# Four edits to a fused graph-network kernel: the table stage's transfers and statistics, two norms in one calculation, ranks over two stages, and the order of VectorE's work in attention

### What is the reference?

```python
x = x + L0_gnn(layernorm(x), src, dst)        # attention over 50000 edges, sorted by dst, 8 heads
#   h = layernorm(layernorm(x)) * g + b; q, k, v = split(h @ Wqkv + bqkv)
#   scores = sum(q[src] * k[dst]) per head; softmax over the edges of each dst
#   agg = segment_sum(v[src] * softmax, dst); then layernorm, feed-forward, residuals
x = x + L0_ffn(layernorm(x))                  # 16 experts, top 2 for each row
x = x + L1_gnn(layernorm(x), edge_index)      # two graph convolutions over the same edges
x = x + L1_ffn(layernorm(x))                  # graph attention over 32768 edges, 4 experts
```

### What was edited?

- Table stage: the loads of x and of the previous edges are issued on ScalarE's queue, VectorE takes x's 25 statistics (`bn_stats`) there, and the clearing is issued as the last transfer, behind the flag rows' landing. The strided load of 512 single elements becomes four loads of whole rows.
- `double_norm`, ahead of the histogram, computes both norms' scale and shift from x's statistics; the two `row_stats` stages and the buffer T0 go, and the projection reads x.
- Attention: tile numbers are loaded every four steps; VectorE's reduction comes before the first addition in one step of four, the lowering of scores comes behind reduction and first addition, and `hot0` is made earlier. GpSimd clears the sums in the projection stage.
- Rank steps: 40 in `first_feed`, 24 in `send_rows`. Edge scatters: 10 turns in `slot_experts`, 6 in the first `count_sums`.

```diff
+def double_norm(nc, parts, rstd0, shift0, rstd, shift):
...
+                link(v.tensor_scalar(c[:], c[:], 1.0 / D, None, ALU.mult))
+                v.tensor_scalar(b[:], c[:], EPS, None, ALU.add).then_inc(var_ready, 1)
+                v.wait_ge(root_ready, 1)
+                link(v.reciprocal(rstd0[:], b[:]))
+                link(v.tensor_tensor(c[:], c[:], rstd0[:], ALU.mult))
+                link(v.tensor_tensor(c[:], c[:], rstd0[:], ALU.mult))
+                v.tensor_scalar(again[:], c[:], EPS, None, ALU.add).then_inc(var_ready, 1)
+                link(v.scalar_tensor_tensor(out=shift0[:], in0=a[:], scalar=-0.5, in1=rstd0[:], op0=ALU.mult, op1=ALU.mult))
+                v.wait_ge(root_ready, 2)
+                link(v.reciprocal(again[:], again[:]))
+                link(v.tensor_tensor(rstd[:], rstd0[:], again[:], ALU.mult))
+                link(v.tensor_tensor(shift[:], shift0[:], again[:], ALU.mult))
...
@@ pair_tables @@
+                for t in range(NT):
+                    v.wait_ge(x_in, 32)
+                    v.bn_stats(out=parts[:, t, :], in_=X0[:, t, :]).then_inc(taken, 1)
+                v.wait_ge(prev_in, 64)
+                link(v.tensor_copy(before[:], prev[:, :, 0]))
...
-                act.wait_ge(blank, 1)
-                for b, (low, count) in enumerate(((1, P - 1), (0, P), (0, P), (0, E_TILES - 3 * P))):
-                    at = (b * P + low - 1) * P
-                    act.dma_start(last_i[low:low + count, b:b + 1],
-                                  dst[at:at + count * P].rearrange("(t l) -> t l", l=P)[:, P - 1:P],
-                                  allow_slow_non_contiguous=True).then_inc(last_in, 16)
+                act.wait_ge(blank, 2)
+                act.wait_ge(loaded, 96)
+                spread_rows(act, X0, table_rows(x), x_in)
+                act.dma_start(prev[1:P, 0, :], dst[P - 1:P * P - 1].rearrange("(t l) -> t l", l=P)).then_inc(prev_in, 16)
+                act.dma_start(prev[:, 1:3, :], dst[P * P - 1:3 * P * P - 1].rearrange("(b t l) -> t b l", b=2, l=P)).then_inc(prev_in, 16)
+                act.dma_start(prev[0:rest, 3, :], dst[full - 1:full + rest * P - 1].rearrange("(t l) -> t l", l=P)).then_inc(prev_in, 16)
+                act.dma_start(prev[rest:rest + 1, 3, 0:tail], dst[E - tail - 1:E - 1].rearrange("(t l) -> t l", t=1)).then_inc(prev_in, 16)
...
-                pieces = BLOCK_CELLS * COL_BLOCKS // (1000 * P)
-                act.dma_start(cells.counts.rearrange("(p r c) o -> p r (c o)", p=P, c=1000),
-                              zeros[:].bitcast(BF16).unsqueeze(1).to_broadcast([P, pieces, 1000])).then_inc(cells_cleared, 16)
                 act.wait_ge(flagged, 2)
                 nc.scalar.mul(flags16[0:PR].rearrange("p b k l -> p k b l"), flags[0:PR], -BIG).then_inc(act_link, 1)
                 act.wait_ge(act_link, 5)
                 act.dma_start(cs.flag_rows_t.ap().rearrange("(b r) x -> r b x", b=4), flags16[0:PR].rearrange("p b k l -> p b (k l)"))\
                    .then_inc(stored, 16)
                 act.wait_ge(stored, 48)
+                pieces = BLOCK_CELLS * COL_BLOCKS // (1000 * P)
+                act.dma_start(cells.counts.rearrange("(p r c) o -> p r (c o)", p=P, c=1000),
+                              zeros[:].bitcast(BF16).unsqueeze(1).to_broadcast([P, pieces, 1000])).then_inc(cells_cleared, 16)
+                act.wait_ge(x_in, 32)
+                act.wait_ge(taken, NT)
...
@@ RunningMax @@
-    def make_ratio(self, v, c):
-        cs, eye = self.cs, self.cs.ident[0:H, 0:H]
+    def mark_first(self, v, c):
+        cs = self.cs
         if c:
             v.wait_ge(self.extra_in, c)
         self.link(v.tensor_scalar(self.hot0[:], cs.count_row[0:H, 0:TN], cs.first_local[:, c:c + 1], None, ALU.is_equal), early=True)
+
+    def make_ratio(self, v, c):
+        eye = self.cs.ident[0:H, 0:H]
...
@@ attend_edges @@
+                    if n % RING == 0:
+                        pe.load(regs, cs.tile_of[0:1, n * PB:n * PB + TURN])
+                        kept[n // RING] = [pe.snap(regs[u], min_val=0, max_val=NT - 1) for u in range(0, TURN, 2)]
                     for u in range(PB):
-                        ins = pe.matmul(kd[n % 2][:, u * D:(u + 1) * D], hotT[:, n % RING, u * P:(u + 1) * P], K[:, tiles[u], :], start=True, stop=True)
+                        tile = kept[n // RING][(n % RING * PB + u) // 2]
...
-                v.memset(acc[:], 0.0).then_inc(cleared, 1)
...
-                    if h == 0:
-                        v.load(regs, cs.tile_of[0:1, m * PB:(m + 1) * PB])
-                        kept[m] = [v.snap(r, min_val=0, max_val=NT - 1) for r in regs]
+                    if m % RING == 0 and h == 0:
+                        v.load(regs, cs.tile_of[0:1, m * PB:m * PB + TURN])
+                        kept[m // RING] = [v.snap(regs[u], min_val=0, max_val=NT - 1) for u in range(0, TURN, 2)]
...
+                    late = chunk_of(n, 3) is not None
+                    if m >= 1 and not late:
+                        add(m - 1, 0)
+                    if n < G:
+                        reduce(n)
+                    if m >= 1 and late:
+                        add(m - 1, 0)
                     if at[2] is not None:
                         peak.lower_scores(v, at[2])
                     if m >= 1:
-                        add(m - 1, 0)
-                    if n < G:
-                        reduce(n)
-                    if m >= 1:
                         add(m - 1, 1)
+                    if at[2] is not None:
+                        peak.mark_first(v, at[2])
...
@@ send_rows @@
+        ranks = Ranks(ph, nc, cs, es, edge_index, first)
+        LEFT = es.tiles // PB - first
         with nc.Block() as block:
+            @block.tensor
+            def _(pe):
+                ranks.start_tensor(pe)
+                for n in range(LEFT):
+                    ranks.tensor(pe, n)
+
+            @block.scalar
+            def _(act):
+                ranks.start_scalar(act)
+                for n in range(LEFT):
+                    ranks.scalar(act, n)
+
             @block.gpsimd
             def _(g):
                 for t in range(NT):
                     if t >= 5:
                         sp.wait_ge(sent[t % 5], t // 5 * 32)
                     sp.dma_start(ring[:, t % 5, :], rows[t * TN:(t + 1) * TN, :]).then_inc(row_in[t % 5], 16)
+                    for n in range(LEFT * t // NT, LEFT * (t + 1) // NT):
+                        ranks.load(sp, n)
...
+                ranks.start_vector(v)
+                for n in range(LEFT):
+                    ranks.compare(v, n)
+                    ranks.place(v, n)
                 v.tensor_tensor(X[:], X[:], beta.unsqueeze(1).to_broadcast([TN, NT, D]), ALU.add).then_inc(beta_added, 1)
                 v.wait_ge(beta_added, 1)
+                ranks.end_vector(v, LEFT)
...
@@ build @@
-                    X0, T0 = sb("X0", [TN, NT, D], c=pro), sb("T0", [TN, NT, D], c=pro)
-                    start_loads(nc, [(X0[:], table_rows(a["x"]))], x_in)
-                    pair_tables(nc, g1, cells, a["src"], a["dst"], zeros, cells_cleared)
+                    X0 = sb("X0", [TN, NT, D], c=pro)
+                    pair_tables(nc, g1, cells, a["src"], a["dst"], zeros, cells_cleared, a["x"], X0, parts)
+                    double_norm(nc, parts, rstd0, shift0, rstd, shift)
                     histogram(nc, cs, a["L1_ffn_edge_index"], es, cells, cells_cleared, 0, 20, (0, 44))
-                    wait_loads(nc, x_in, 1)
                     start_loads(nc, [(x_slots.rearrange("(t p) d -> p t d", p=P), zeros[:, 0:D].unsqueeze(1).to_broadcast([P, X_TILES, D]))],
                                 slots_filled)
-                    row_stats(nc, "st0", X0, rstd0, shift0, parts)
-                    row_stats(nc, "st1", T0, rstd, shift, parts, source=X0, norm=(rstd0, shift0))
...
+                    def first_counts(g):
+                        g.memset(sums[:], 0.0).then_inc(sums_cleared, 1)
+                        send_counts(g, cells, 44, 80)
+                        g.wait_ge(sums_cleared, 1)
...
-                           a["L0_gnn_W_out"].rearrange("(e f) d -> e f d", e=2), parts, es, a["L1_ffn_edge_index"], (0, E2 // P // PB),
+                           a["L0_gnn_W_out"].rearrange("(e f) d -> e f d", e=2), parts, es, a["L1_ffn_edge_index"], (0, 40),
...
-                             up_in, down_in, es, sorted_edges, 14)
+                             up_in, down_in, es, sorted_edges, 10)
...
-                           [a[f"L1_gnn_{k}"] for k in ("b1", "g1", "be1")], XT1, edges=(es, sorted_edges, 14, es.turns))
+                           [a[f"L1_gnn_{k}"] for k in ("b1", "g1", "be1")], XT1, edges=(es, sorted_edges, 10, es.turns))
```

More of the change, by code:

```diff
@@ L81, in chain, with row_stats @@
     return link
-def row_stats(nc, name, X, rstd, shift, parts, taken_before=False, source=None, norm=None):
+def row_stats(nc, name, X, rstd, shift, parts, taken_before=False):
```

(61 more changed lines are left out.)

31 lines of the change are left out of this document (15 added, 16 removed).

### What does the profiler show before the change?

One profiled execution on the slowest core, in us unless ns is written; L12 is line 12 of the kernel. 1 busy time (PEld: TensorE's weight loads), 2 busy tenths in 40 slices (PEclk: granted clock), 3 DMA queues, 4 the chain that ended last, 5 costly groups with the idle time before them and its releaser, 6 DMA issues. The chain is left out here.

```text
span 3330.7 us, 42638 instructions
## 1 busy us (share of the span) xinstructions
PE 2174.0 (65%) x9941; PEld 1529.8 (46%) x9942; DVE 1667.3 (50%) x4648; ACT 1164.3 (35%) x3457; POOL 1570.4 (47%) x1761
## 2 busy tenths in 40 slices
PE   0128676777776159995319993069798689999340
PEld 0115455555554036664306662044534568887230
DVE  3367688888887656675402220461462311111674
ACT  0251666776675125543103331120100144443210
POOL 0244666666663377772277676641000166775000
PEclk9999789888998569997559996589798689999555
DMA  4742777777775222224543332435440044544008
GB/s 151 269 140 84 229 203 207 212 203 199 213 212 120 42 61 74 74 74 137 165 111 86 90 91 55 90 124 169 148 153 23 7 103 98 101 87 73 16 1 192
DMA packets 283795, 407.03 MB, mean 122 GB/s; under 512 B 68604, under 2 KB 206514, under 8 KB 283362
## 3 DMA queue, kind: packets, MB, share of 16 engines
q1 hardware_dynamic: 158791, 211.17, 21.8%
q0 software_dynamic: 79152, 135.14, 17.4%
q10 hardware_dynamic: 45675, 58.68, 5.4%
HBM read 327.42 MB, written 77.31 MB: 122 GB/s over the span
## 5 line engine op out<-in xcount | busy, mean ns | idle before, releaser
L1327 POOL DMA_INDIRECT att_ring<-qv_rows,g_src_of x448 | 436.3, 974 | 274.7 <-DVE att_wv L1468 117.3
L466 POOL DMA_INDIRECT counts<-cell_count,cell_at x391 | 398.1, 1018 | 226.1 <-issue 114.3
L1418 PE MATMUL att_part<-att_wv,att_hot 128*125 128x265 f32 x896 | 278.0, 462 | 194.3 <-DVE att_wv L1468 143.7
L1130 POOL DMA_INDIRECT gscore_ring<-g_rows,gscore_idx x288 | 272.6, 946 | 121.9 <-issue 81.0
L1418 PEld LDWEIGHTS att_part<-att_wv,att_hot 128*125 128x125 f32 x896 | 186.6, 219 | 261.2 <-issue 185.7
L1108 POOL DMA_INDIRECT sorted_edges<-slot_payload,slot_at x224 | 215.7, 963 | 99.2 <-issue 54.7
L1406 PE MATMUL att_kd<-K,att_hotT 125*128 x896 | 246.9, 424 | 19.1 <-ACT att_hotT L1362 11.5
L1406 PEld LDWEIGHTS att_kd<-K,att_hotT 125*128 125x128 f32 x896 | 187.5, 218 | 58.6 <-issue 26.8
L1899 PE MATMUL le_yp<-le_W,le_hidden 128*125 128x256 f32 x800 | 194.1, 389 | 9.2 <-DVE le_stage L1934 9.2
L1887 PE MATMUL le_hp<-UT,le_W 128*128 128x313 f32 (+1 forms) x640 | 185.2, 433 | 2.4 <-DMA le_W<-in_L_ffn_W 2.4
L1934 DVE TENSOR_TENSOR le_stage<-le_yp,le_B 125x256 f32<-125x256 f32 x100 | 42.3, 424 | 247.1 <-PE le_yp L1899 246.9
(11 more groups left out here) (568 smaller groups left out, 4716.1 us busy)
## 6 DMA issues: line engine op xcount, KB each, us to landing
sum_ring<-counts SPq DMA_DIRECT2D x70, 625.0 KB
counts<-zeros ACTq DMA_DIRECT2D x1, 25000.0 KB, 72.9
gscore_Lb<-g_local_rows SPq DMA_DIRECT2D x72, 250.0 KB
ff_r_rows<-in_L_ffn_edge_index SPq DMA_DIRECT2D x64, 256.0 KB
att_Lb<-g_local_rows SPq DMA_DIRECT2D x112, 125.0 KB
att_c_rows<-key_rows SPq DMA_DIRECT2D x50, 256.0 KB
y_parts<-le_stage SPq DMA_DIRECT2D x100, 125.0 KB
last_Y<-y_parts SPq DMA_DIRECT2D x20, 600.0 KB
```

The lines of the kernel that those rows point to most:

```text
L466: g.indirect_dma_start(out=cells.counts, out_offset=bass.IndirectOffsetOnAxis(ap=cells.cell[:, k:k + 1], axis=0), in_=cells.count[:, k:k + ...
L1130: g.indirect_dma_start(out=ring[:, k, :], out_offset=None, in_=table, in_offset=bass.IndirectOffsetOnAxis(ap=idx[:, h, k:k + 1], axis=0)). ...
L1327: g.indirect_dma_start(out=ring[:, s, u, :], out_offset=None, in_=qv_dram, in_offset=bass.IndirectOffsetOnAxis(ap=cs.src_of[:, k:k + 1], a ...
L1418: ins = pe.matmul(part[k % 3][:, 0:C], hot[:, m % 3, u, :], wv[:, m % 2, u, :], start=u % 2 == 0, stop=u % 2 == 1)
```

### What were the times without the change?

| what | us |
|---|---|
| median of three runs (lowest, highest) | 3323.42 (3320.19, 3336.75) |
| the profiled execution's own time, its span | 3332.45, 3330.7 |
| clearing `counts<-zeros` issued at, landed after | 62.8, 72.9 |
| store of the flag rows (`L834`), issued at, its queue held for | 67.59, 58.49 |
| load of x for `finish_attention` issued at | 1098.85 |
| gathers of attention: first, last | 339.45, 1045.28 |
| POOL: 448 gathers, mean of one; usual gap between two | 0.974; 0.30 |
| VectorE in 1215 to 1553 (feed-forward with all ranks) | 233.6 busy of 338 |
| of that stage's rank steps (64): comparing L1076, picking L1084, one-hots L863 and L864, places L1089 | 91.7 + 20.3, 58.2 + 20.9, 16.8 + 44.5, 10.5 |
| of the same rank steps on TensorE: L1032, L1017, L1007 | 73.7, 36.8, 25.6 |
| TensorE, 1641 to 1733 (`send_rows`) | 0.0 busy, granted clock 0.50 |
| GpSimd, 1641 to 1733: 50 scatters of rows | 62.3 busy |
| VectorE in `slot_experts`, last instruction | about 2027.9 |
| first count sums: first scatter of edges, last of 32; next stage's first load | 2213.9, 2262.6; 2362.8 |

### What happened to the run time?

Change in run time: -3.7%.

The kernel takes 3205.16 us (median of four, 3202.85 to 3216.11) against 3326.38 us of the kernel before in the same comparison: ratio 0.9633, 95% interval 0.9611 to 0.9655, about 121 us less. The profiled execution has a span of 3201.1 us against 3330.7.

The account below looks back on a forecast made before the run. Stages run one after another, so savings were summed by stage, VectorE pacing attention and GpSimd's count writes limiting feed-forward: 25 + 45 + 28 - 28 + 33 - 5 = 98 us off 3323, predicting 3225 us, range 3190 to 3265.

Parts of the forecast that it names:

- sending rows: Sending-rows stage: 24 more rank steps at about 4.2 us on VectorE plus 7 us for beta, 110 to 120 against 92: 28 us lost.
- slots: Slots stage: scatters ended some 35 us behind VectorE's last work; with 160 instead of 224 they end first: 33 us saved.
- front: Table and norms: moving the clearing brings nothing by itself; two norm stages between 215 and 242 us go, 25 us net saved.
- Feed-forward: Feed-forward stage: 24 fewer rank steps take 51 us from TensorE, but 241 count writes need 307 of 338 us: 28 us saved.
- count sums: First count sums: 96 scatters at 6.2 us per four take about 149 us of a stage of 147: 5 us lost.
- Attention: Attention stage: reordering and rarer tile loads address 73 us of VectorE's waits; other engines' near pace leaves 45 us saved.
- The slower way: Attention loses 20 us as later lowering holds back ScalarE, low-clock rank steps in sending rows cost 80, count sums 30: 3367 us.

### Why was the prediction right, and where its terms were off?

The forecast was 3225 us (3190 to 3265), 98 us less; the kernel takes 3205.16 us, 121 us less by the ratio of 0.9633. Summed over the stages, all that was gained beyond the forecast is one term, the 25 us by which sending rows was forecast too dear; the misses of the other terms (slots 6 us better, front 8 us worse) cancel.

**The main cause.** The time went in three places. The largest is the split of the rank steps and edge scatters: alone it took the kernel before from 3330.70 to 3264.43 us (ratio 0.9811, about 63 us). Attention's edits alone took it to 3289.31 us (0.9893, about 36 us). The rest is the front: two norm stages replaced by one short calculation that runs while the clearing is under way. It was not run alone. By subtraction some 23 us are left for it, with an uncertainty of about 20 us from the three intervals; by the start of attention's first load it is 17.3 us, and 9 to 21 us over all seven traces with the new front. The stages are separated by barriers, and each stage's length changed only in the kernels that change it, within the spread of single executions.

**Feed-forward, forecast 28 us, measured 29.9.** Right, for the reason given: with 24 rank steps fewer the stage is held by GpSimd's 241 count writes. They need 1.27 us each, 307 us, and ran from 1152 to 1462 us; before they also waited 29.1 us for counts from ScalarE. That this is the floor was shown by moving eight more rank steps out: the stage stayed at 331.7 us and the kernel became about 28 us slower.

**Slots, forecast 33 us, measured 39.0.** Right: GpSimd's last scatter came at 2065.0 us, behind VectorE's last work at 2027.9; with 160 scatters instead of 224 it came 58 us ahead of VectorE's. The count sums lost 5.7 us (forecast 5), since 96 scatters there last as long as the stage.

**Sending rows, forecast 28 us lost, measured 2.6: the term that was most wrong.** The step that failed is the price of "about 4.2 us" for a rank step on VectorE, added up from the busy times of its groups. The stage's timeline shows 3.15 us from one step to the next (start us, us):

```profile
1574.84 0.26 DVE L901 TENSOR_TENSOR send_r_hotA<-count_row,sort_a 128x100 bf16<-128x100 f32 x1
1575.01 0.67 DVE L902 TENSOR_TENSOR send_r_hotB<-count_row,sort_b 128x500 bf16<-128x500 f32 x1
1575.60 0.35 DVE L1121 SCALAR_TENSOR_TENSOR send_r_same<-send_r_rows,sort_lanes,sort_earlier 128x128 f32<-128x128 int32 x1
1575.87 0.08 DVE L1121 DVE_READ_ACCUMULATOR send_r_same<-send_r_rows,sort_lanes,sort_earlier 128x1 f32 x1
1575.87 0.48 DVE L1121 SCALAR_TENSOR_TENSOR send_r_same<-send_r_rows,sort_lanes,sort_earlier 128x256 f32<-128x256 int32 x1
...
1577.99 0.26 DVE L901 TENSOR_TENSOR send_r_hotA<-count_row,sort_a 128x100 bf16<-128x100 f32 x1
```

An instruction starts before the recorded end of the one ahead of it (1575.01 while the first lasts until 1575.10), and the reading of an accumulator at 1575.87 starts at the same time as the next comparison. Summed durations overcount a dense VectorE by a third here (4.2 against 3.15). The rows of the kernel before already said so: the seven groups of its 64 rank steps add up to 262.9 us, more than the 233.6 us for which VectorE was busy at all in that stage. Correctly priced, 24 steps and beta are 24 x 3.15 + 6.8 = 82 us. With some 6 us until the first comparison, at 1559.8 us, that is the measured 88.5, hardly more than the 85.9 us that the stage took for GpSimd's scatters alone. With 32 steps the sum is 108 us, and the stage took 113.1. The other side of the term was off as well: the 92 us it compared with begin some 6 us ahead of the stage's first load.

**Attention, forecast 45 us, measured 44.7 in one execution and about 36 for the edits alone.** The hit on 44.7 is in part luck: another execution of the old attention took 748.6 us instead of 760.1, and with it the gain is near 33. The reasoning behind the total was right only in part. It took three waits of VectorE, 73 us together (for the factor of the sums and for the lowering of the scores, both behind TensorE, and the issue waits at the loads of tile numbers), and held the gain down because the other engines were close to the same pace. That waits do not add is what the runs show, stronger than it was said. Attention took 748.6 and 760.1 us before; 712.4 with rare tile loads alone, 724.4 with the new order alone, 715.4 with both. The rare loads alone give all of the gain, the new order alone gives 24 to 36 us, and the order gives nothing on top of the rare loads. The next limit was named rightly and sized too low: 605 us for GpSimd's 476 issues. In the kernel after they take some 650 us, because its gathers last 1.07 us on the mean instead of 0.97, and GpSimd waits only 18 us for VectorE; why they last longer was not isolated. Nor is GpSimd alone at the limit: with a quarter of the gathers left out attention was still 703.0 us, while GpSimd waited 208 us for VectorE. When one wait is removed another grows: for TensorE's products with the old order (33.4 and 32.2 us), for gathers with the new one (26.2 us). Which round trip holds those 703 us was not isolated.

**Front, forecast 25 us, measured 17.3 up to attention's first load.** The mechanism was right in the main: the clearing's place does not matter, shown by issuing it first again (3206.81 us), and the two norms are what left the path: from the start of the last count write to the load of the bias row it was 34.0 us and is 6.3. The term was over-sized by what follows them: the projection stage takes 10.6 us longer. The filling of the experts' slots, issued at 214 us, used to run under the norms; now it runs beside the loads of biases and weights. VectorE starts on the bias row 11.7 us after that load's issue instead of 6.0, and waits 13.2 us for the norm's affine rows at the start of the projection, against 8.2 before: together about the 10.6 us. That the filling does this is argued from their coming together; no run moved it.

One reading in the term was wrong without harm. The count writes of the kernel before did not wait for the clearing: it landed at 135.7 us, and the first write, at 146.15, waited for ScalarE's first counts. In the kernel after the clearing is issued at 63.2 us instead of 62.8 but runs beside the histogram's loads of rows. It takes 90.6 us to land instead of 72.9, so that now the first write does wait for it and comes at 154 us. The Trainium skill (Trainium Kernel Development and Optimization, Key Constraints) says that transfers issued by several engines run on the same 16 DMA engines and interleave; the trace agrees, 90.6 against 72.9 us. The 44 writes themselves, 1.27 us apart instead of 1.46 on the mean, made up for the later start: the last begins at 208.92 us against 209.07.

**The slower way** that was named, ScalarE held back by a later lowering, did not come: VectorE's wait for ScalarE in weighing was 0.3 us, and ScalarE's own wait for the lowered scores fell from 173.7 to 145.0 us. Rank steps in sending rows did run at the low level of TensorE's clock (0.50 granted), but VectorE set their pace: it was busy for 39.55 of 40 us there.

### What carries over to other kernels?

Where stages end at barriers, look up in each which engine ends last and move work from it into a stage where that engine idles; stop where the next engine takes over, as GpSimd's writes did here. Price work that moves by the distance between two starts in the timeline, not by adding busy times; where groups add up to more than the engine's busy time, they overlap. And do not add the waits of one engine: in a loop with several engines at nearly the same pace, removing either of two waits may give all that removing both gives.

### What did the runs show of the hardware that had not been expected?

- Loading tile numbers into registers in each step showed as issue waits of VectorE of up to 0.8 us, 24.8 us in attention before. With VectorE's loads in every step again and nothing else changed, attention was 8 us longer than in the kernel after; TensorE's loads put back beside them added nothing (724.4 against 723.7 us).
- In sending rows TensorE was recorded busy for 37.4 of 40 us while its granted clock stayed at 0.50, the 1.2 GHz level, whereas the same rank steps between the feed-forward products ran at 0.89 on the mean. (Windows of the kernel after: us, busy of each engine, granted clock, DMA share, GB/s.)

```profile
1560.00:1600.00 40.00, 37.39 (x193) 29.35 (x193) 39.55 (x245) 11.74 (x37) 32.08 (x27) 0.50 0.71 210
...
1151.00:1485.00 334.00, 259.60 (x1367) 193.81 (x1367) 160.46 (x848) 153.32 (x570) 236.42 (x241) 0.89 0.28 80
```

- GpSimd's gathers in attention had a mean of 0.95 to 0.98 us in the kernels where GpSimd waited 61 to 208 us for VectorE, and of 1.06 to 1.08 us in those where it waited only 14 to 21 us; the median stayed at 0.95 us in all. Why some last longer was not isolated.
- The clearing of 25 MB took 72.9 to 74.7 us to land with little beside it and 90.6 to 99.3 us with the histogram's 5 MB of row loads beside it (20 loads of 256 KB).
